# Attention and experts on one core: the softmax's rows of maxima written by ScalarE instead of by transfers

**Profiler page.** The page is one execution under the profiler, slowest core; times in us unless marked ns, Lnnn a source line. Parts: engine busy times, 40 slices in busy tenths (PEclk is TensorE's granted clock), DMA queues, the critical chain, the costliest instruction groups (busy, mean ns, idle before and its releaser), DMA issues. The chain is left out here.

```text
span 3061.1 us, 46953 instructions
## 1 busy us (share of the span) xinstructions
PE 2833.1 (93%) x17729; PEld 2175.1 (71%) x17729; DVE 1822.0 (60%) x2758; ACT 1300.4 (42%) x2200; POOL 1525.2 (50%) x994
## 2 busy tenths in 40 slices
PE   5999999999999999999999951599999999999998
PEld 4677777777777777777777630488888888788887
DVE  4776776777677677777767738535343443535331
ACT  3555565665565556556555520122222232322221
POOL 2787787787777778777877742111111211111111
PEclk8999999999999999999999975699999999999999
DMA  5455545545555454654545321113233332323321
GB/s 172 118 154 146 170 135 160 150 128 156 160 147 145 143 160 136 170 160 122 155 147 170 105 77 55 55 38 100 64 80 87 71 86 53 110 43 94 74 45 19
DMA packets 147301, 348.97 MB, mean 114 GB/s; under 512 B 16240, under 2 KB 17520, under 8 KB 140976
## 3 DMA queue, kind: packets, MB, share of 16 engines
q1 hardware_dynamic: 130736, 311.93, 34.5%
q0 software_dynamic: 14336, 33.56, 6.1%
q10 hardware_dynamic: 2048, 1.05, 0.1%
HBM read 227.33 MB, written 117.70 MB: 113 GB/s over the span
## 5 line engine op out<-in xcount | busy, mean ns | idle before, releaser
L659 ACT ACTIVATE probs<-ps_exp 128x512 f32<-128x512 f32 x1024 | 611.3, 599 | 468.6 <-PE ps_exp L490 457.8
L843 DVE TENSOR_REDUCE mx<-ps_max 128x1 f32<-128x512 f32 x1024 | 670.7, 685 | 181.6 <-PE ps_max L480 177.3
L990 POOL TENSOR_TENSOR psumk<-psumk,probs 128x1024 f32<-128x1024 f32 x256 | 612.2, 2391 | 27.8 <-ACT probs L659 1.7
L1674 POOL DMA_INDIRECT out<-y,idx_out x64 | 102.8, 1606 | 919.3 <-DVE y L1570 683.7
L990 POOL TENSOR_TENSOR psumk<-probs 128x1024 f32<-128x1024 f32 x128 | 304.4, 2378 | 365.4 <-PE ps_av L518 339.1
L490 PEld LDWEIGHTS ps_exp<-qs,ks 100*128 100x128 f32 x2048 | 367.9, 190 | 153.7 <-DMA qs<-rows 50.7
L490 PE MATMUL ps_exp<-qs,ks 100*128 100x256 f32 x2048 | 435.7, 295 | 32.5 <-DMA qs<-rows 30.4
L480 PE MATMUL ps_max<-ks,qs 98*128 98x512 f32 x1024 | 399.7, 411 | 15.5 <-DVE mx L843 11.2
L1428 PE MATMUL ps_h<-exT_hi,ew_hi 128*128 128x512 f32 x1024 | 401.8, 392 | 1.5 <-DVE exT_lo L1546 1.5
L1428 PE MATMUL ps_h<-exT_lo,ew_hi 128*128 128x512 f32 x1024 | 399.2, 390 | 0.0
L1428 PE MATMUL ps_h<-exT_hi,ew_lo 128*128 128x512 f32 x1024 | 398.8, 389 | 0.0
(11 more groups left out here) (203 smaller groups left out, 4971.5 us busy)
## 6 DMA issues: line engine op xcount, KB each, us to landing
qs<-q_parts SPq DMA_DIRECT2D x192, 256.0 KB, 4.4
ks<-k_parts SPq DMA_DIRECT2D x192, 256.0 KB, 6.6
w_stage<-in_weights SPq DMA_DIRECT2D x48, 1024.0 KB, 4.9
tok<-in_x SPq DMA_DIRECT2D x32, 1024.0 KB, 6.8
k_parts<-k_st SPq DMA_DIRECT2D x64, 512.0 KB, 2.9
q_parts<-q_st SPq DMA_DIRECT2D x64, 512.0 KB, 6.5
ctx_f<-in_ctx SPq DMA_DIRECT2D x64, 256.0 KB, 7.4
out<-tok SPq DMA_DIRECT2D x64, 256.0 KB, 4.5
```

What stands on the lines that cost most here:

```text
L659: nc.scalar.activation(probs[:, kt, h, :], ps_exp[:, h, :], ACT.Exp, scale=SCALE).then_inc(exp_done, 1)
L843: nc.vector.tensor_reduce(out=mx[:, qt, pair:pair + 1], in_=ps_max[:, qt, :], axis=AX_X, op=ALU.max).then_inc(max_done, 1)
L990: nc.gpsimd.tensor_tensor(out=psumk[:, :, :], in0=probs[:, 0] if step == 0 else psumk[:, :, :], in1=probs[:, step + 1], op=ALU.add).then_i ...
L1674: pool.indirect_dma_start(out=out, out_offset=bass.IndirectOffsetOnAxis(ap=idx_out[:, i:i + 1], axis=0), in_=y[:, i % HTT, :], in_offset=N ...
```

**Old kernel.**

| | before |
|---|---|
| time, median of 3 runs | 3062.48 us |
| the profiled execution: its time / its span | 3062.96 us / 3061.1 us |
| busy over the span: TensorE / VectorE / ScalarE / GpSimd | 93% / 60% / 42% / 50% |
| 500 to 800 us (attention): TensorE / VectorE / ScalarE / GpSimd | 292.73 / 220.39 / 176.78 / 233.24 of 300 us |
| granted TensorE clock from 500 to 800 us, and from 1780 to 3060 us | 1.00 and 0.93 |

**Reference program.**

```python
qh = split_heads(layernorm(x) @ wq.T + bq)      # 16 heads x 512 x 32 for each of 16 batches
kh = split_heads(ctx @ wk.T + bk)
vh = split_heads(ctx @ wv.T + bv)
scores = einsum('bhqd,bhkd->bhqk', qh, kh) / sqrt(32)
scores = where(mask == 0, -1e9, scores)
attn = softmax(scores, axis=-1)                 # subtracts each query's maximum
x = x + merge_heads(einsum('bhqk,bhkd->bhqd', attn, vh)) @ wo.T + bo
x = x + experts(layernorm(x))
```

**Modification.** VectorE copies the columns of maxima to high parts and subtracts for the low parts, before the transpose, so that one transpose gives eight rows: four high parts and four low parts, one for each head. ScalarE writes these eight rows with one instruction from PSUM into qs, the same eight rows for each of the four heads. In ks each head gets eight constant rows that hold -1 in its own high and low row and 0 elsewhere (made once from `pick`, by ScalarE). As the score matmuls of both kinds now use all 106 rows, the eight rows of qs must be zero while the maxima are sought: GpSimd zeroes them two units ahead. The rows of the mask move behind them, to rows 104 and 105, and get there by transfers from a small buffer.

```diff
-    ROWS_MASK = 3 * DK
-    ROWS_MAX = ROWS_MASK + 2
-    ROWS = ROWS_MAX + 2
-    MX_ROWS = 16 * 2
+    ROWS_MAX = 3 * DK
+    ROWS_MASK = ROWS_MAX + 2 * HG
+    ROWS = ROWS_MASK + 2
...
             def scores_max(unit, u, pair, qt):
                 if pair == 0:
-                    need(pe, mx_split, 2 * unit)
+                    need(pe, mx_rows, unit)
+                    need(pe, zero_done, unit - 3)
...
-                nc.tensor.matmul(ps_max[:, qt, :], qs[0:ROWS_MAX, par, pair, q], ks[0:ROWS_MAX, par, pair, :],
+                nc.tensor.matmul(ps_max[:, qt, :], qs[0:ROWS, par, pair, q], ks[0:ROWS, par, pair, :],
                                  start=True, stop=True).then_inc(sc_max, 1)
...
             def scores_exp(unit, u, kt, pair):
                 if kt == 0 and pair == 0:
-                    pe.wait_ge(mx_rows, MX_ROWS * (unit + 1))
+                    pe.wait_ge(mx_rows, unit + 1)
...
             def maxima(unit):
-                pe.wait_ge(max_done, QT * HG * (unit + 1))
+                pe.wait_ge(mx_split, 2 * (unit + 1))
                 for qt in range(QT):
-                    last = nc.tensor.matmul(ps_max[0:HG, 0, qt * P:(qt + 1) * P], mx[:, qt, :], ident[:, :],
+                    last = nc.tensor.matmul(ps_max[0:2 * HG, 0, qt * P:(qt + 1) * P],
+                                            mx_parts[:, qt, :, :].rearrange("p s h -> p (s h)").bitcast(F32), ident[:, :],
                                             is_transpose=True, start=True, stop=True)
...
-            def stack_max(unit, u, row):
+            def place_maxima(unit, u):
                 par, q0 = (u // 2) % 2, (u % 2) * QW
-                act.wait_ge(mx_split, 2 * unit + 1 + row)
-                act.dma_start(qs[ROWS_MAX + row:ROWS_MAX + row + 1, par, :, q0:q0 + QW].bitcast(F32),
-                              (mx_hi, mx_lo)[row].bitcast(F32)).then_inc(mx_rows, 16)
-
-            def maxima_hi(unit):
                 act.wait_ge(mxT_done, unit + 1)
-                need(act, mx_rows, MX_ROWS * unit)
-                nc.scalar.activation(mx_hi, ps_max[0:HG, 0, 0:QW], ACT.Copy).then_inc(mx_split, 1)
+                nc.scalar.activation(qs[ROWS_MAX:ROWS_MASK, par, :, q0:q0 + QW],
+                                     ps_max[0:2 * HG, 0, 0:QW].rearrange("r (o q) -> r o q", o=1).broadcast_to([2 * HG, HG, QW]),
+                                     ACT.Copy).then_inc(mx_rows, 1)
...
             act.wait_ge(pool_init, POOL_INIT)
-            act.wait_ge(stack_init, 2)
+            act.wait_ge(pick_done, 1)
+            for par in range(2):
+                nc.scalar.activation(ks[ROWS_MAX:ROWS_MASK, par, :, :],
+                                     pick[ROWS_MAX:ROWS_MASK, :].rearrange("r (h o) -> r h o", o=1).broadcast_to([2 * HG, HG, S]),
+                                     ACT.Copy).then_inc(stack_init, 1)
...
                     if not (last and u == UNITS - 1):
-                        maxima_hi(unit + 1)
-                        stack_max(unit + 1, (u + 1) % UNITS, 0)
+                        place_maxima(unit + 1, (u + 1) % UNITS)
                     fill("a", "k")
-                    if not (last and u == UNITS - 1):
-                        stack_max(unit + 1, (u + 1) % UNITS, 1)
...
-            def maxima_lo(unit):
+            def split_maxima(unit):
+                dve.wait_ge(max_done, QT * HG * (unit + 1))
+                need(dve, mxT_done, unit)
+                nc.vector.tensor_copy(mx_parts[:, :, 0, :], mx[:, :, :]).then_inc(mx_split, 1)
                 dve.wait_ge(mx_split, 2 * unit + 1)
-                nc.vector.tensor_tensor(out=mx_lo, in0=ps_max[0:HG, 0, 0:QW], in1=mx_hi.bitcast(F32),
+                nc.vector.tensor_tensor(out=mx_parts[:, :, 1, :], in0=mx[:, :, :], in1=mx_parts[:, :, 0, :].bitcast(F32),
                                         op=ALU.subtract).then_inc(mx_split, 1)
...
                     if has_next:
                         maximum(unit + 1, 3)
+                    if has_next:
+                        split_maxima(unit + 1)
                     fill("a", "k", "o")
-                    if has_next:
-                        maxima_lo(unit + 1)
...
+            def zero_rows(unit, u):
+                par, q0 = (u // 2) % 2, (u % 2) * QW
+                pool.wait_ge(sc_exp, 2 * KT * (unit - 3))
+                need(pool, psumk_done, 3 * (unit - 2))
+                nc.gpsimd.memset(qs[ROWS_MAX:ROWS_MASK, par, :, q0:q0 + QW].bitcast(F32), 0.0).then_inc(zero_done, 1)
+                pool.wait_ge(zero_done, unit - 3)
...
                     if not (first and u == 0):
                         add_up(unit - 1, 2)
+                    if not (first and u < 2) and not (last and u >= UNITS - 2):
+                        zero_rows(unit + 2, (u + 2) % UNITS)
```

More of the change, by code:

```diff
@@ L94, in attention @@
         mx = sb("mx", [P, QT, HG])
+        mx_parts = sb("mx_parts", [P, QT, 2, HG], F32R)
+        pick = sb("pick", [P, HG])
         rows3 = sb("rows3", [64 + E, QW], F32R)
-        mx_hi, mx_lo, rscore = rows3[0:HG, :], rows3[32:32 + HG, :], rows3[64:64 + E, :]
+        mask_st = [rows3[32 * i:32 * i + 2, :] for i in range(2)]
+        rscore = rows3[64:64 + E, :]
         wg = sb("wg", [P, CT, E])
@@ L123, in attention @@
         stack_init = sem("stack_init")
+        stack_ones = sem("stack_ones")
         bv_done = sem("bv_done")
@@ L135, in attention @@
         mx_rows = sem("mx_rows")
+        zero_done = sem("zero_done")
+        pick_zero, pick_done = sem("pick_zero"), sem("pick_done")
         exp_done = sem("exp_done")
@@ L308, in stack_row @@
             def stack_row(b, par):
-                sp.wait_ge(row_done, 2 * b + par + 1)
-                for h in range(1, HG):
-                    sp.dma_start(ks[ROWS_MASK:ROWS_MAX, par, h, :].bitcast(F32), ks[ROWS_MASK:ROWS_MAX, par, 0, :].bitcast(F32)).then_inc(row_stack, 16)
+                sp.wait_ge(row_done, 2 * (2 * b + par + 1))
+                for i in range(2):
+                    sp.dma_start(ks[ROWS_MASK:ROWS, par, :, i * QW:(i + 1) * QW].bitcast(F32),
+                                 mask_st[i].bitcast(F32).rearrange("r (o q) -> r o q", o=1).broadcast_to([2, HG, QW])).then_inc(row_stack, 16)
             def store_x2(b, t):
@@ L534, in _ @@
             pe.wait_ge(k_stack, 3 * 16)
-            pe.wait_ge(row_stack, 3 * 16)
+            pe.wait_ge(stack_init, 3)
+            pe.wait_ge(row_stack, 32)
             for pair in range(HG):
@@ L569, in body @@
                             if u == 1:
-                                pe.wait_ge(row_stack, 96 * b + 96)
+                                pe.wait_ge(row_stack, 64 * b + 64)
                             if u == UNITS - 1:
-                                pe.wait_ge(row_stack, 96 * b + 96 + 48)
+                                pe.wait_ge(row_stack, 64 * b + 96)
                         half_max(0, 0)
@@ L673, in mask_row @@
                 need(act, sc_exp, 2 * KT * (UNITS * (b - 1) + 6 + 2 * par))
-                nc.scalar.activation(ks[ROWS_MASK:ROWS_MAX, par, 0, :], keep[ROWS_MASK:ROWS_MAX, :], ACT.Identity,
-                                     scale=unmask[ROWS_MASK:ROWS_MAX, :], bias=masked[ROWS_MASK:ROWS_MAX, :]).then_inc(row_done, 1)
-            def stack_max(unit, u, row):
+                need(act, row_stack, 32 * (2 * b + par))
+                for i in range(2):
+                    rows = slice(32 * i, 32 * i + 2)
+                    nc.scalar.activation(mask_st[i], keep[rows, i * QW:(i + 1) * QW], ACT.Identity,
+                                         scale=unmask[rows, :], bias=masked[rows, :]).then_inc(row_done, 1)
+            def place_maxima(unit, u):
                 par, q0 = (u // 2) % 2, (u % 2) * QW
-                act.wait_ge(mx_split, 2 * unit + 1 + row)
-                act.dma_start(qs[ROWS_MAX + row:ROWS_MAX + row + 1, par, :, q0:q0 + QW].bitcast(F32),
-                              (mx_hi, mx_lo)[row].bitcast(F32)).then_inc(mx_rows, 16)
-            def maxima_hi(unit):
                 act.wait_ge(mxT_done, unit + 1)
-                need(act, mx_rows, MX_ROWS * unit)
-                nc.scalar.activation(mx_hi, ps_max[0:HG, 0, 0:QW], ACT.Copy).then_inc(mx_split, 1)
+                nc.scalar.activation(qs[ROWS_MAX:ROWS_MASK, par, :, q0:q0 + QW],
+                                     ps_max[0:2 * HG, 0, 0:QW].rearrange("r (o q) -> r o q", o=1).broadcast_to([2 * HG, HG, QW]),
+                                     ACT.Copy).then_inc(mx_rows, 1)
             def output_hi(unit, u, o_done):
@@ L714, in _ @@
                     read(-1, *PROLOGUE[i], ps_job[i % 2], i + 1)
-            maxima_hi(0)
-            stack_max(0, 0, 0)
-            stack_max(0, 0, 1)
+            place_maxima(0, 0)
             def body(b, first, last):
@@ L867, in moments @@
                     nc.vector.bn_aggr(out=mv[:, 0, t, :], in_=stats[:, 0, t, :]).then_inc(mv1, 1)
```

(22 more changed lines are left out.)

**After the run.** The edit hardly moved the run time (+0.35%).

The changed kernel took 3074.31 us (median of 8 runs, 3070.98 to 3081.47), the kernel before 3062.25 us (8 runs). The ratio is 1.0035, 95% interval 1.0022 to 1.0048: slower by about 12 us. Its profiled execution took 3075.25 us, with a span of 3073.5 us.

The account below looks back on a forecast made before the run. TensorE was taken to bound the attention stage, busy 292.7 of 300 us. The sum was 3062.5 - 33 + 4 + 3 = 3036.5 us, set to 3039 for a possible further wait; range 3020 to 3061 us.

Parts of the forecast that it names:

- The removed wait: Start of a unit: first score matmul no longer waits for two transfers writing the maxima; 33 us won over 128 units.
- The step that failed: Before the transposes: they now wait for VectorE's split, two small operations of 0.2 to 0.4 us; 3 us over all units.
- The rival: Every unit: split with semaphores takes 0.7 us, TensorE waits 0.3 us, 38 us in all; ends near 3072; slower given 0.11.
- another wait behind the removed one: On TensorE: it may find another wait behind the removed one, so 3036.5 us was raised to 3039.
- The prologue: Ahead of the first weight split: ScalarE writes 2048 elements per partition twice, one taking 1.91 us; 4 us charged.
- ScalarE's write of 8x1024 elements: After the transposes: estimated 1.0 us, ending four microseconds before the next unit needs it.
- GpSimd's zeroing: On GpSimd: about 0.9 us, falling into its idle time before the sums.

Follow-up runs that it names:

- the three repairs together: Changed kernel with maxima in PSUM, selecting rows written by GpSimd and the next batch's x loaded earlier: 3030.79 us, ratio 0.9898 to the kernel before.

**Why the prediction was wrong.**

The change was forecast to make the kernel faster, 3039 us (3020 to 3061), and it took 3074.31 us, 12 us slower than before. The main cause is the split of the maxima on VectorE: its two small operations read their inputs from SBUF and were held, the copy in 58 of 128 units and the subtraction in six, until an instruction that GpSimd was running had ended. With nothing changed but the maxima kept in PSUM, the same chain of operations took 3042.64 us, 31.7 us less than the changed kernel.

- **The removed wait was sized right.** The prediction took 33 us for the wait of a unit's first score matmul for the exponentials for the two transfers that wrote the maxima. The stretch from a unit's first score matmul for the maxima to that one, the start of the unit, took 97.0 us before and 61.0 us after, over 126 units: 36 us.
- **The step that failed: "two small operations should take 0.2 to 0.4 us, so I charge 3 us over all units".** This was the charge for splitting the maxima ahead of the transposes; no row was read for it, and it left out what the operations could be made to wait for. The stretch of the unit up to the transposes, in which they stand, grew by 41.5 us over 126 units, of which 27.4 went away with the maxima in PSUM. In themselves the operations do take 0.17 us each. But 58 of the 128 copies took longer, up to 2.02 us, and each of those ended with a GpSimd instruction. In the third unit of a batch, where GpSimd is in its 2.4 us additions, the copy took 1.73 us on average (over the 14 batches between the first and the last) and the part of the unit ahead of the transposes grew from 7.11 to 8.52 us; with the maxima in PSUM it was 7.12 us again and every copy took 166 to 169 ns, 88 of them wholly inside a GpSimd instruction. The Trainium skill, "SBUF — State Buffer", section "Who interferes with whom", says that a VectorE copy in a 2-port mode shares a port pair with GpSimd and that "Whoever issues first gets the shared pair for the whole instruction; the other fully blocks", and that a VectorE instruction with two SBUF inputs contends with a GpSimd instruction that reads SBUF. By that rule the trace agrees for the held operations: the held copies end with GpSimd's instruction, its memset among them, and the subtraction, held up to 2.23 us, is not held once one of its inputs is in PSUM. That the copy ran in such a mode no row shows. And the trace does not agree everywhere: 29 copies ran inside a GpSimd instruction (15 on 128x4 elements, 14 on 128x512 integers) and took 0.17 us; why those were not held is left open.
- **The rival named the right place with the wrong reason.** The strongest way to the other side was a split of 0.7 us in every unit, ending near 3072 us. The time came within 3 us of that, which is luck: the cost was not a longer chain spread evenly. Six units of eight lost at most 0.12 us, and the same chain cost almost nothing with the maxima in PSUM.
- **A second wait lay beside the removed one.** The prediction added 2.5 us for another wait behind the removed one. In the second unit of a batch TensorE had waited 1.34 us for the transfers, and VectorE, in 11 of 14 batches at the same time, for the next batch's x, whose statistics stand ahead of the maxima. With TensorE's wait gone, VectorE's became visible: the stretch of that unit up to the transposes grew by 1.04 us, 14.6 us in 14 batches. Loading x three units earlier, with nothing else changed, took 7.8 us off the changed kernel.
- **The prologue cost what was charged, or up to 2.6 us more.** 4 us were charged for ScalarE's writing of the constant rows ahead of the first weight split. The two writes took 3.70 us, and the first transposes came 6.6 us later than before; with GpSimd writing these rows they came at 70.0 us instead of 75.6, and the kernel took 9.6 us less. Part of this is scatter: in three kernels with the same prologue the first transposes came at 72.6 to 75.6 us, so 3.6 to 6.6 us later than in the one profile of the kernel before.
- **Two other terms were rightly small.** ScalarE's write of 8x1024 elements took 1.01 us and the starts of the units, at 0.47 us throughout, do not wait for it; GpSimd's zeroing took 0.95 us and no matmul of these units waits for it. But it was not free in GpSimd's idle time, as the prediction had it: 21 of the 58 held copies ended with one of these memsets and took 0.29 to 0.70 us.

The account closes, in the profiled executions: 6.6 us lost in the prologue, 36.0 won at the starts of the units, 41.5 lost from there to the transposes, 1.8 in the rest of the units. So the last transposes came 14.0 us later (1765.7 and 1779.7 us); behind them 1.6 us were won back, and the span is 12.4 us longer. With the three repairs together the kernel took 3030.79 us, 31 us less than before the change: about what the removed wait was worth.

**What to carry to other kernels.**

A small operation put on a critical chain is priced by what it can be made to wait for, not by its size: ask where its operands lie and which other engine is in a long instruction at that moment. Where an engine's short operation shows widely scattered durations, compare their ends with the ends of another engine's instructions; the wait is inside the duration. And when a wait is removed, look in the same unit for the other engine that was waiting at the same time: its wait is what remains.

**What the runs showed of the hardware.**

A VectorE copy of 128x8 float32 from SBUF to SBUF took 0.17 us when nothing held it and up to 2.02 us beside GpSimd; from PSUM to SBUF it took 166 to 169 ns in all 128 cases, beside a GpSimd that was as busy (1642.0 us against 1643.7). The 1024 reductions of 128x512 from PSUM that stand around it kept their mean: 685 ns before and after. The 4x256 subtraction of the kernel before, with one input in PSUM, took 412 to 415 ns in all 128 units. That the holding is as short as the rest of one GpSimd instruction, and that it falls in the same place of each batch, made it cost one TensorE wait per batch rather than an even slowdown: the page's shares of busy time (VectorE 60% before and after) show nothing of it.
